# Row sums of four chunks per block from loads by rows, and nine instead of ten chunks of layer two in pass one

### What is the reference?

```python
h = relu(layernorm(x))                                  # x: 10000 x 128, adj: 10000 x 10000, f32
x = x + relu(adj @ (items @ Wi.T + bi) + h @ Wu.T + bu)   # layer one
h = relu(layernorm(x))
d = rowsum(adj) ** -0.5                                 # 0 where the row sum is 0
x = x + (d[:, None] * adj * d[None, :] @ h) @ W.T + b     # layer two
```

### Which lines change?

In blocks 1 to 18 chunks 12 to 15 (kind Q) are no longer added up by VectorE and GpSimd. Their part of adj comes a second time, by rows: eight loads of 128 rows x 1024 columns (512 KB) per block into one place, rows_in, each summed by ScalarE in one activation with accum_out; the next load is issued one step after the sum. VectorE adds the two halves to the sums when it saves them. EARLY goes from 10 to 9, so chunk 9 of layer two moves from pass one to pass two in blocks 10 to 19. The sum of NATIVE_UNTIL goes from 49 to 47, and the orders are new.

```diff
--- before.py
+++ after.py
@@ -7,20 +7,27 @@
 R = P * C
 NB = 20
 LAST = N - (NB - 1) * R
-EARLY = 10
+EARLY = 9
+HALVES = 2
 RAW, SPLIT = 5, 2
 EPS = 1e-5
 WARM = 8
 WHOLE_H2 = (10, 11, 12)
+ROW_SUMMED = (12, 13, 14, 15)
+ROW_AT = {4: 0, 6: 1, 8: 2, 10: 3, 12: 4, 14: 5, 16: 6, 18: 7}
 BIAS_AT = {5: (0, 1), 6: (2, 3)}
 
 
 STAY_NATIVE = (11,)
-NATIVE_UNTIL = {9: 10, 8: 8, 7: 7, 6: 7, 5: 6, 4: 5, 3: 3, 2: 3}
+NATIVE_UNTIL = {9: 10, 8: 9, 7: 8, 6: 6, 5: 6, 4: 2, 3: 3, 2: 3}
 
 
 def is_native(b, k):
     return k in STAY_NATIVE or b < NATIVE_UNTIL.get(k, 0)
+
+
+def by_rows(b, k):
+    return 1 <= b < NB - 1 and k in ROW_SUMMED
 
 
 TAIL = (N - (NB - 1) * R) % P
@@ -36,6 +43,7 @@
         self.native = is_native(b, k) if p == 1 else b == 0 and k in WHOLE_H2
         self.cols = min(R, N - b * R)
         self.tail = k == NB - 1
+        self.by_rows = p == 1 and by_rows(b, k)
         self.tiles = C // 2 if self.tail else C
         self.width = C * self.cols
         self.items = p == 1
@@ -43,19 +51,19 @@
 
 
 ORDERS = [
-    "NSNSSSNSNSNSNSNSSNNS",
-    "NSSSNNSNSSNNNSNNSSDS",
-    "NSSSNSSNDNNSNSNNSNSD",
-    "SSNDSSSNNNSNDSNSSNSD",
-    "NSDSNSDNDSNSNSNSSNSD",
-    "NSDSSSSNDNSDNSNNDSDS",
-    "NSSSNSNDSNSDDDSSDNSD",
-    "SSSDSSDNSDDNDSNSDSSD",
-    "NSSSDSSDDDSDSDNSDSSD",
-    "NSSDSSDDDDNSDSSSDDDS",
-    "NSDSSSSDDDSDDDDSDSSD",
-    "NSDSSSSDDSDDDDSSDSDD",
-    "SSSDSSNSDDDDDDDSSDDS",
+    "NSSNSNSSSNSNNSNSNSSN",
+    "NSQSQSSNSNNNNNNNQQSD",
+    "SSDQNSQQNNNSNNSNNQSD",
+    "NSQDQNQNSSDNQSSNSNSD",
+    "NSDQSNQSDNNQSNDSQNSD",
+    "NSDQSNSQNNDDQNQSDNSD",
+    "NSDQQNSSDSDQNDSDQNSD",
+    "NSQSDDSDQDQQNNDSDNSD",
+    "NSSQDQDQDSNQNDDSDSDD",
+    "SSDQDSQQDDNQSDDNDSDD",
+    "SSDSDQNQSDDQDDSDQDSD",
+    "NDSSQDDSDDDSQDQDSQDS",
+    "NSDSSDDDSDDSSSDSDSDS",
 ]
 
 
@@ -63,6 +71,7 @@
 
     kinds = {"D": [k for k in range(NB) if k < min(b, EARLY)],
              "N": [k for k in range(NB) if is_native(b, k)]}
+    kinds["Q"] = [k for k in range(NB) if by_rows(b, k)]
     kinds["S"] = [k for k in range(NB) if all(k not in ks for ks in kinds.values())]
     return [kinds[c].pop(0) for c in ORDERS[min(b, 11) if b < NB - 1 else 12]]
 
@@ -70,18 +79,21 @@
 STEPS = []
 for b in range(NB):
     order = order_of(b)
-    assert sorted(order) == list(range(NB)) and NB - 1 not in order[:2]
+    assert sorted(order) == list(range(NB)) and NB - 1 not in order[:2] and not any(by_rows(b, order[i]) for i in (0, 1, -1))
     STEPS += [Step(1, b, pos, k, NB) for pos, k in enumerate(order)]
 for b in range(NB):
     order = list(range(min(b, EARLY), NB))
     STEPS += [Step(2, b, pos, k, len(order)) for pos, k in enumerate(order)]
 split_steps = []
-planes = 0
+planes, sums, stacks = 0, 0, 0
 for g, st in enumerate(STEPS):
     st.g = g
     st.slot, st.loads = g % RAW, g // RAW + (g % RAW > 0)
-    planes += st.p == 1 and st.pos >= 2 and not st.tail
-    st.planes = planes
+    sums += st.p == 1 and not st.by_rows
+    planes += st.p == 1 and st.pos >= 2 and not st.tail and not st.by_rows
+    st.sums, st.planes = sums, planes
+    stacks += st.p == 1 and st.tail
+    st.stacks = stacks
     st.s = None
     if not st.native:
         st.s = len(split_steps)
@@ -149,7 +161,7 @@
 NEEDED_AT = {st.g: max([c.number + 1 for c in conversions if c.first_use == st.g], default=0) for st in STEPS}
 
 
-def gnn_kernel(nc, adj, adj_last, items, xs, wi, wu, w, bi, bu, bl, out):
+def gnn_kernel(nc, adj, adj_last, adj_rows, items, xs, wi, wu, w, bi, bu, bl, out):
     f32, f32r = mybir.dt.float32, mybir.dt.float32r
     ALU, ACT = mybir.AluOpType, mybir.ActivationFunctionType
 
@@ -168,6 +180,7 @@
     raw = sb("raw", [128, RAW, C * R])
     a_hi = sb("a_hi", [128, SPLIT, C * R], f32r)
     a_lo = sb("a_lo", [128, SPLIT, C * R], f32r)
+    rows_in = sb("rows_in", [128, C * R // HALVES])
     acc_plane = sb("acc_plane", [128, R])
     part = acc_plane
     s_t = sb("s_t", [128, R])
@@ -193,6 +206,7 @@
     newt, rs = sb("newt", [128, 3 * C]), sb("rs", [128, 3 * C])
     shift = sb("shift", [128, 2 * C])
     sums_sb = sb("sums_sb", [128, C])
+    row_sums = sb("row_sums", [128, 2, HALVES, C])
     nonzero = sb("nonzero", [128, C])
 
     def ps(name):
@@ -229,6 +243,7 @@
         "x1_stored", "h2_stored", "part_stored", "out_stored"))
     dve_link, cleared, stack_cleared = sem("dve_link"), sem("cleared"), sem("stack_cleared")
     stack_ready = sem("stack_ready")
+    rows_loaded, rows_added = sem("rows_loaded"), sem("rows_added")
 
     def h2_target(n):
 
@@ -247,8 +262,8 @@
                         sp.wait_ge(chunk_used, old.g + 1)
                     else:
                         sp.wait_ge(a_lo_ready, old.s + 1)
-                    if old.p == 1:
-                        sp.wait_ge(summed, old.g + 1)
+                    if old.p == 1 and not old.by_rows:
+                        sp.wait_ge(summed, old.sums)
                         if old.tail:
                             sp.wait_ge(stack_ready, old.b + 1)
                         elif old.pos >= 2:
@@ -300,17 +315,17 @@
                         pool.wait_ge(bias_ready, C * st.b)
                     nc.gpsimd.tensor_tensor(a_hi[low], raw[STACK[2]:STACK[2] + TAIL, st.slot, 3 * n:4 * n],
                                             a_hi[low].bitcast(f32), ALU.subtract).then_inc(stack_ready, 1)
-                if st.pos < 2 or st.tail:
+                if st.pos < 2 or st.tail or st.by_rows:
                     return
-                if st.pos and STEPS[st.g - 1].tail:
-                    pool.wait_ge(stack_ready, st.b + 1)
+                if st.stacks:
+                    pool.wait_ge(stack_ready, st.stacks)
                 plane = acc_plane[:, 0:n]
                 if st.native:
                     pool.wait_ge(raw_loaded[st.slot], 16 * st.loads)
-                    pool.wait_ge(summed, st.g)
+                    pool.wait_ge(summed, st.sums - 1)
                 else:
                     pool.wait_ge(a_lo_ready, st.s + 1)
-                if st.pos == 2 or st.planes == planes_before(st.b) + 1:
+                if st.planes == planes_before(st.b) + 1:
                     pool.wait_ge(plane_begun, st.b + 1)
                 else:
                     pool.wait_ge(plane_summed, st.planes - 1)
@@ -323,8 +338,7 @@
                 pool.wait_ge(bias_scaled, n + 1)
                 if n == 0:
                     pool.wait_ge(consts_loaded, 16 * 4)
-                if STEPS[(n + 1) * NB + pos].tail:
-                    pool.wait_ge(stack_ready, n + 2)
+                pool.wait_ge(stack_ready, STEPS[(n + 1) * NB + pos].stacks)
                 for c in BIAS_AT[pos]:
                     nc.gpsimd.tensor_tensor(tmp[:, c], tmp[:, c], bu_sb[:], ALU.add).then_inc(bias_ready, 1)
 
@@ -360,6 +374,20 @@
                 else:
                     act.wait_ge(h2_loaded[c.k - EARLY], 16)
                 nc.scalar.activation(feat[c.hi][:], feat_f32[c.lo][:], ACT.Copy).then_inc(feat_hi_ready, 1)
+
+            def load_rows_of_adj(i):
+
+                if i:
+                    act.wait_ge(rows_added, i)
+                act.dma_start(rows_in[:], adj_rows[i // (HALVES * C), i % (HALVES * C)]).then_inc(rows_loaded, 16)
+
+            def add_rows(b, c):
+                i = HALVES * C * (b - 1) + c
+                act.wait_ge(rows_loaded, 16 * (i + 1))
+                if b >= 3:
+                    act.wait_ge(sums_saved, b - 1)
+                nc.scalar.activation(rows_in[:], rows_in[:], ACT.Copy,
+                                     accum_out=row_sums[:, b % 2, c % HALVES, c // HALVES:c // HALVES + 1]).then_inc(rows_added, 1)
 
             def load_constants():
                 for dst, src in ((wi_sb, wi), (wu_sb, wu), (bi_sb, bi), (bu_sb, bu)):
@@ -478,6 +506,12 @@
                     norms(st.turn, st.pos, st.p == 1, st.turn > 0)
                 if st.turn == 0 and st.pos == 3:
                     load_constants()
+                if 1 <= st.turn < NB - 1 and st.pos in ROW_AT:
+                    add_rows(st.b, ROW_AT[st.pos])
+                if 1 <= st.turn < NB - 1 and st.pos - 1 in ROW_AT and HALVES * C * (st.b - 1) + ROW_AT[st.pos - 1] + 1 < HALVES * C * (NB - 2):
+                    load_rows_of_adj(HALVES * C * (st.b - 1) + ROW_AT[st.pos - 1] + 1)
+                if st.turn == 0 and st.pos == 17:
+                    load_rows_of_adj(0)
                 if st.turn == NB and st.pos == 12:
                     load_second_constants()
                 if st.turn > NB and st.pos == 3:
@@ -533,7 +567,7 @@
                 def planes_of(o):
                     return raw[:, o.slot, 0:3 * n].rearrange("p (t n) -> p t n", t=3)
 
-                if st.pos == 0:
+                if st.pos == 0 or st.by_rows:
                     return
                 dve.wait_ge(raw_loaded[st.slot], 16 * st.loads)
                 if st.pos == 1:
@@ -549,10 +583,10 @@
                                             raw[:, st.slot, 3 * n:4 * n], ALU.add).then_inc(plane_begun, 1)
```

(16 more changed lines are left out.)

### What does the profiler show before the change?

How to read it: one execution, slowest core, us unless ns; L and a number is a source line. 1 busy time by engine, 2 the same in 40 slices (tenths; PEclk the granted TensorE clock), 3 DMA queues, 4 the chain that set the end, 5 groups by cost and what they waited for, 6 DMA issues and landing times.

```text
span 2256.7 us, 26528 instructions
## 1 busy us (share of the span) xinstructions
PE 2239.2 (99%) x9848; PEld 1762.2 (78%) x9848; DVE 2102.3 (93%) x1798; ACT 1253.7 (56%) x1024; POOL 553.2 (25%) x448
## 2 busy tenths in 40 slices
PE   8999999999999999999999999999999999999999
PEld 5666677777778888888888888889788888888887
DVE  7999999999999999999999999998888888888888
ACT  3354444455555455455455455456677676767665
POOL 2443433333323323324324324332000000000000
PEclk9999999999999999999999999999999999999999
DMA  9988877877777767776776776768999999999997
GB/s 384 350 334 312 312 292 303 312 276 275 285 270 264 271 252 256 272 271 241 273 271 240 274 268 244 275 209 332 409 395 402 402 392 400 413 408 411 413 409 300
DMA packets 118208, 714.93 MB, mean 317 GB/s; under 512 B 13120, under 2 KB 14144, under 8 KB 38208
## 3 DMA queue, kind: packets, MB, share of 16 engines
q1 hardware_dynamic: 98928, 679.72, 78.8%
q10 hardware_dynamic: 19152, 33.53, 4.0%
HBM read 695.45 MB, written 17.74 MB: 316 GB/s over the span
## 4 chain that ended last, share of the span: by engine, by line
PE 93%; DVE 3%; ACT 1%; DMA 1%; issue 1%; SPq 0%; ACTq 0%; DVEq 0%
PE s_ps L721 21%; PE s_ps L712 21%; PE s_ps L714 21%; PE s_ps L704 10%; PE part_ps L712 6%; PE part_ps L714 6%; PE part_ps L721 6%; DVE a_lo L524 2%; ACT a_hi L352 1%; DVE acc L553 1%; PE nat L746 1%; PE nat L744 1%; PE nat L766 1%; PE h_ps L736 1%; DMA feat_f<-items 1%
## 5 line engine op out<-in xcount | busy, mean ns | idle before, releaser
L352 ACT ACTIVATE a_hi<-raw 128x2048 fp32r<-128x2048 f32 (+1 forms) x583 | 1091.0, 1877 | 726.9 <-PE s_ps L714 343.5
L524 DVE TENSOR_TENSOR a_lo<-raw,a_hi 128x2048 fp32r<-128x2048 f32 (+3 forms) x583 | 1265.2, 2175 | 124.8 <-ACT a_hi L352 121.5
L712 PE MATMUL s_ps<-a_hi,feat 128*128 128x512 f32 (+1 forms) x2252 | 893.1, 398 | 5.6 <-ACT a_hi L352 5.5
L714 PE MATMUL s_ps<-a_hi,feat 128*128 128x512 f32 (+1 forms) x2252 | 864.2, 385 | 0.0
L317 POOL TENSOR_TENSOR acc_plane<-acc_plane,raw 128x512 f32<-128x512 f32 (+1 forms) x340 | 433.6, 1275 | 974.1 <-DVE a_lo L524 882.4
L553 DVE TENSOR_TENSOR acc<-acc,raw 128x1536 f32<-128x1536 f32 (+1 forms) x360 | 619.6, 1721 | 3.6
L721 PE MATMUL s_ps<-a_lo,feat 128*128 128x512 f32 (+1 forms) x2252 | 602.6, 388 | 5.6 <-DVE a_lo L524 4.7
L712 PEld LDWEIGHTS s_ps<-a_hi,feat 128*128 128x128 f32 x2252 | 423.6, 188 | 101.4 <-issue 17.4
L714 PEld LDWEIGHTS s_ps<-a_hi,feat 128*128 128x128 f32 x2252 | 423.8, 188 | 93.4 <-issue 13.1
L721 PEld LDWEIGHTS s_ps<-a_lo,feat 128*128 128x128 f32 x2252 | 411.9, 188 | 107.1 <-DVE a_lo L524 28.3
L704 PE MATMUL s_ps<-raw,feat_f 128*128 128x512 f32 (+1 forms) x576 | 256.2, 591 | 0.4 <-DMA raw<-adj 0.4
(11 more groups left out here) (69 smaller groups left out, 716.2 us busy)
## 6 DMA issues: line engine op xcount, KB each, us to landing
raw<-adj SPq DMA_DIRECT2D x624, 1024.0 KB, 6.7
raw<-adj_last SPq DMA_DIRECT2D x30, 544.0 KB, 4.6
x_and_d<-x1d ACTq DMA_DIRECT2D x20, 258.0 KB, 5.2
x_in<-x_and_d ACTq DMA_DIRECT2D x20, 258.0 KB, 10.2
feat_f<-items SPq DMA_DIRECT2D x20, 256.0 KB, 9.7
x_in<-xs ACTq DMA_DIRECT2D x20, 256.0 KB, 4.2
out<-res ACTq DMA_DIRECT2D x20, 256.0 KB, 7.5
part_of_second<-res ACTq DMA_DIRECT2D x18, 256.0 KB, 2.0
```

The source lines that it names most:

```text
L352: nc.scalar.activation(a_hi[:, st.s % SPLIT, 0:st.width], raw[:, st.slot, 0:st.width], ACT.Copy).then_inc(a_hi_ready, 1)
L524: nc.vector.tensor_tensor(a_lo[:, st.s % SPLIT, 0:width], raw[:, st.slot, 0:width], a_hi[:, st.s % SPLIT, 0:width].bitcast(f32), ALU.subtr ...
L712: nc.tensor.matmul(out_, feat[lo][:, t], high[:, t * n:t * n + n], start=opens and t == 0, stop=False)
L714: last = nc.tensor.matmul(out_, feat[hi][:, t], high[:, t * n:t * n + n], start=False, stop=False)
```

### What were the times without the change?

| what | before |
|---|---|
| median of the runs | 2259.56 us |
| the profiled execution's own time | 2258.52 us |
| its span | 2256.7 us |
| PE, matmul, busy | 2239.2 us (99%) |
| DVE (VectorE) busy | 2102.3 us (93%) |
| ACT (ScalarE) busy | 1253.7 us (56%) |
| POOL (GpSimd) busy | 553.2 us (25%) |
| DMA, whole span | 714.93 MB, mean 317 GB/s |
| L553, sums on DVE, all forms | x360, 619.6 us busy |
| L317, sums on POOL, all forms | x340, 433.6 us busy |

### Faster or slower?

New time over old: 1.0354, so slower.

The changed kernel takes 2340.35 us, the median of 4 runs (2329.35 to 2348.25), against 2260.16 us of the kernel before on the same chip: ratio 1.0354, 95% interval 1.0322 to 1.0386. That is 80 us slower. Its runs also lie 19 us apart, those before 1.6 us. The profiled execution took 2348.25 us, the slowest of the four, with a span of 2346.5 us.

What follows compares the result with a forecast made beforehand. The prediction took TensorE as the bound (busy 2239.2 of 2256.7 us). Savings of 1.4 to 2.5 us against 1 to 2 us of new waits left the time where it was: 2259 us, 8 in 10 between 2250 and 2277.

Steps and rivals of the forecast that it cites:

- the relief of VectorE: 18 blocks: four sums of 1759 ns fewer in each, about 127 us of VectorE time; no saving by itself.
- The cost of the sums: ScalarE: 144 half-size passes at an estimated 1.05 us each, 151 us in all, none of it on TensorE's path.
- I allow 1 to 2 us of new waits: First blocks, DMA share 0.91 and 0.87: ScalarE waits for each half-size load before splitting the next chunk; 1 to 2 us.
- the other side: Pass one: adj and row loads delay each other, each pass holds a split 0.1 us; 2273 us; slower by over 0.2%: 0.35.
- the move of chunk 9: Ten blocks: twelve matmuls (2.72 us) per block leave pass one and return in pass two; about zero, at best -1 us.
- the forecast -1.4 us for the two chunks: TensorE's path: two fewer whole-precision chunks, about 3.43 us of matmuls each against 2.72 us for a split one; -1.4 us.

### Why was the prediction wrong?

The forecast was no change: 2259 us, at most 2277. Measured: 2340.35 us.

**The main cause.** Each half-size load for the row sums was waited for by ScalarE, which works through its program in order; there was one place for the loads, and the next was issued only one step of the block's order before its sum. ScalarE idled 255.7 us in front of these sums, the splits behind them came late, and TensorE idled 58.8 us in blocks 1 to 19 where it had idled 0.6 us. It is shown by a pair of kernels with the same loads, sums and matmuls, both with eight chunks of layer two in pass one: with one place 2368.5 us, with two places and the load issued two sums ahead 2283.95 us, 84.6 us less, while the waits fell from 277.2 to 4.2 us and a load took as long to land as before (6.3 and 6.9 us).

The Trainium skill states in "PSUM — Partial Sum Buffer", Engine vs sequencer instructions, that the queues of ScalarE, VectorE and GpSimd are strictly first in, first out; and in "DMA: Bandwidth & Descriptors", Rules for kernel authors, to issue a load early and wait on its semaphore late. The trace agrees with the first: the split at 143.90 us stood behind the sum at 142.27 us. The pair of kernels agrees with the second: the earlier issue was worth 84.6 us.

**The idle time is not all of the loss.** A kernel with the same matmuls and ScalarE sums, but only the first of the 144 loads made, took 1464.0 us for blocks 1 to 19 of pass one, the changed kernel 1536.0. Of these 72.0 us, 47.8 are idle time of TensorE and 24.2 are the same matmuls taking longer. Part of that is the clock, which fell after idle time: in the changed kernel the granted clock was below 0.9 in 42 stretches of 1 us there, with one load only in 7, and in the kernel before in none. By an estimate from these stretches (busy time times the missing share of the clock, 14.6 against 2.7 us) the clock cost about 12 of the 24.2 us. The rest was not told apart.

**What held: against the kernel before, the relief of VectorE brought nothing.** The prediction said that work taken from VectorE is no saving by itself, as TensorE is the bound. With all ScalarE sums kept but only the first load made, so that neither traffic nor wait was left, the kernel took 2274.27 us, 15.5 us more than before, although VectorE was busy 76 us less. That does not hold for every order of the chunks: with the new orders and the sums back on VectorE and GpSimd the kernel took 2304.46 us, 30.2 us more, so the new orders need the relief. The cost of the sums was right too: 152.1 us measured, 151 estimated; a read of the accumulator, 0.19 us behind each sum, was not in the estimate.

**Wrong step 1: "I allow 1 to 2 us of new waits".** This is the step that failed. That ScalarE would wait for each load was named, but it was judged by its spare time, given as 21 to 31 us busy of 58 (the rows cited say 21.01 and 30.16). Idle time of an engine on average says nothing of a wait at a fixed place in its program. The sum that was due is that of one link, an estimate: the landing of half a chunk (median 6.1 us) and the sum (1.06 us) are over 7.1 us for every two steps of the order, while TensorE does two split chunks in 5.4 us and two whole-precision ones in 6.9 us. Where no chunk with both layers stood in the pair, the row loads were the slower chain. The profile of the kernel before gave a warning: the loads of 256 and 258 KB on the same queue, half the size, took a median of 4.2 to 10.2 us to land, by their tile. How little TensorE's matmuls set the length of pass one is seen in the kernel with one place and eight layer-two chunks in pass one instead of nine: pass one lost the matmuls of eleven chunks and ended at 1620.2 instead of 1617.8 us.

**Wrong step 2: the size of the other side.** The strongest way to slower was put at 0.1 us per sum, 2273 us. With the moved chunk already in, adding the rows to the old orders cost 75.7 us (2270.28 to 2345.94 us), or 0.53 us per sum. It was also put down to loads of adj and of the rows that delay each other. That is not the main cause: with two places, where all loads are made and hardly waited for, the time was within 9.7 us of that with one load. In the changed kernel ScalarE even waited less for the loads of adj than before (17.6 against 43.0 us from 70 to 1640 us); with two places it waited 56.0 us for them, so some crowding is there once the main wait is gone.

**Wrong step 3: the move of chunk 9 is "about zero".** Made alone, it cost 11.4 us. Pass two pays 26.7 us, as the term said (ten chunks, one of them narrower, of 2.7 us), but pass one gives back only 15.0. VectorE keeps its work and is busy for 97.5% of that stretch, and from 78 to 1520 us weight loads wait 11.3 us for its half of the split, where none did before. The 15.0 and the 11.3 us nearly make the 26.5 us that the matmuls took, by an estimate of 0.2265 us for each of 117. In the changed kernel the 27.0 us of pass two are paid as well, and pass one, which hangs on the row loads, shows nothing of the gain.

**What is left open.** From before to after by way of the two kernels with old orders: moving the chunk +11.4 us, the rows with one place +75.7 us, new orders and two fewer whole-precision chunks -5.6 us. These are differences of medians along one chain, so that they add up to the 80 us measured says nothing by itself; the last lies within the spread of the runs, and the forecast -1.4 us for the two chunks in it was not measured alone. Why the kernel with one load only stays 15.5 us above before is not settled. 11.4 us would fit the moved chunk, but VectorE was busy for only 91% of pass one there (1327.37 of 1464.00 us), and pass one was no shorter than with the chunk moved alone (1464.0 and 1460.2 us). TensorE waited 5.4 us for ScalarE's splits from 78 to 1520 us; how much the ScalarE sums or the orders cause was not told apart.

### What carries over to other kernels?

A load that an in-order engine waits for needs a lead in time longer than its landing under load. Compare landing plus use with the time the bound engine takes between two such places, not with the average idleness of the waiting engine. Where one place can't give that lead, weigh a second one against what its memory costs: here it brought 84.6 us, and to free the memory by moving one more chunk cost 28 us. And before work is moved out of a stage, check the second-busiest engine there: it can keep part of the gain.

### What did the runs show of the hardware?

A stall costs more than its length. Stretches of the changed kernel around the 11 us wait and a later, 2.3 us one (columns as above; granted clock third from the end):

```profile
134.00:145.00 11.00, 0.82 (x2) 0.00 (x0) 0.00 (x0) 2.75 (x5) 0.00 (x0) 0.71 0.66 264
145.80:149.00 3.20, 3.13 (x8) 2.52 (x9) 2.89 (x2) 2.58 (x5) 0.00 (x0) 0.52 0.13 51
149.00:155.00 6.00, 6.00 (x29) 4.58 (x27) 5.05 (x3) 3.66 (x4) 1.29 (x1) 1.00 0.90 307
159.20:162.60 3.40, 3.40 (x10) 2.62 (x9) 3.33 (x4) 0.09 (x1) 1.28 (x1) 0.51 0.97 347
163.00:168.00 5.00, 5.00 (x24) 4.12 (x23) 5.00 (x4) 4.01 (x4) 0.00 (x0) 1.00 0.56 217
```

At both places the granted clock was about 0.5 for over 3 us of TensorE's work (0.52 and 0.51), the 1.2 GHz level, and matmuls started 0.43 us apart; then it was 1.00 again, the 2.4 GHz level. At the first place it had fallen during the 11 us of idle time. At the second, after 2.3 us of idle time, matmuls resumed at 157.63 us, started 0.23 us apart until 159.1 us, and only then 0.43 us apart. The Trainium skill, "TensorE: Matmul & The Clock Gate", Part 1, states that the array's clock is at the 1.2 GHz level when it is idle or cold. The trace agrees at the first place; at the second the fall came later than the idle time. By an estimate from the lengths and clocks in these rows, some 1.5 us are lost at each place on top of the idle time.

The time became less steady as well: 19 us lie between the fastest and the slowest run of the changed kernel, 31 us with one place and eight layer-two chunks in pass one, and 2.5 us with two places.
